# Second attention: softmax sums inverted on ScalarE, heads normalised one step later on VectorE

### What does this kernel compute?

```python
    q = jnp.einsum('bsd,hde->bhse', queries, Wq)
    k = jnp.einsum('bsd,hde->bhse', keys, Wk)
    v = jnp.einsum('bsd,hde->bhse', values, Wv)
    scores = jnp.einsum('bhqe,bhke->bhqk', q, k) / math.sqrt(HD)
    mask = pos[None, :] > valid_lens[:, None]
    scores = jnp.where(mask[:, None, None, :], jnp.float32(-1000000.0), scores)
    attn = jax.nn.softmax(scores, axis=-1)
    out = jnp.einsum('bhqk,bhke->bhqe', attn, v)
    out = out.transpose(0, 2, 1, 3).reshape(queries.shape[0], queries.shape[1], H * HD)
    return out @ Wo
...
x = x + jnp.tanh(g_xattn[0]) * _L0_xattn_ref(_layernorm(x), ctx_1024, ...)
x = x + jnp.tanh(g_ffn[0]) * _L0_ffn_ref(_layernorm(x), ...)
x = x + jnp.tanh(g_xattn[1]) * _L1_xattn_ref(_layernorm(x), ctx_1024, ctx_1024, mask_B_ik0, ...)
x = x + jnp.tanh(g_ffn[1]) * _L1_ffn_ref(_layernorm(x), ...)
```

### What does the change do?

In the second attention the reciprocal of the softmax sums is no longer one VectorE instruction (L736) but two ScalarE activations, Ln from PSUM and then Exp with scale -1, placed behind the exponential of tile t-1, for tile t-2. VectorE's normalisation of the heads stood at the end of step t for tile t-1; now it stands for tile t-2 between the maxima and the differences of tile t. The addition of the router bias follows it there, for tile t-5 in place of t-4, and VectorE's loop has one step more.

```diff
--- before.py
+++ after.py
@@ -693,7 +693,7 @@
             s = att
             for i in range(TPB):
                 stats_a_dve(dve, i)
-            for t in range(0, NT + 4):
+            for t in range(0, NT + 5):
                 i = one(t - 3)
                 if i is not None and i >= DVE_NORMS:
                     dve.wait_ge(s.xo, NT + i)
@@ -706,6 +706,19 @@
                         scores = ps[:, 2 * half:2 * half + 2, 0:HG * NKEY].rearrange("p g (h k) -> p g h k", k=NKEY)
                         nc.vector.tensor_reduce(mx[:, h].rearrange("p (g h) -> p g h", g=2), scores, AX.X,
                                                 ALU.max).then_inc(s.max, 1)
+                i = one(t - 2)
+                if i is not None:
+                    dve.wait_ge(s.rec, NT + 2 * i + 2)
+                    if i >= 2:
+                        dve.wait_ge(s.mixed, i - 1)
+                    nc.vector.tensor_tensor(heads_t[:, i % 2, :], heads_ps, sums_rec[:, :], ALU.mult
+                                            ).then_inc(s.normed, 1)
+                i = one(t - 5)
+                if i is not None:
+                    dve.wait_ge(s.logit, NT + i + 1)
+                    nc.vector.tensor_tensor(logits[:, i, :], logit1_ps, rb[:, 1, :], ALU.add).then_inc(s.logit_out, 1)
+                i = one(t)
+                if i is not None:
                     if i >= 1:
                         dve.wait_ge(s.exp, NT + i)
                     for half in range(2):
@@ -730,19 +743,6 @@
                     nc.vector.bn_aggr(mv[:, 4 + i % 4, :], stats[:, 2 + i % 2, :]).then_inc(s.mv_b, 1)
                 for i in STATS_A.get(t, ()):
                     stats_a_dve(dve, i)
-                i = one(t - 1)
-                if i is not None:
-                    dve.wait_ge(s.pv, NT + i + 1)
-                    nc.vector.reciprocal(sums_rec[:, :], sums_ps).then_inc(s.rec, 1)
-                    dve.wait_ge(s.rec, NT + i + 1)
-                    if i >= 2:
-                        dve.wait_ge(s.mixed, i - 1)
-                    nc.vector.tensor_tensor(heads_t[:, i % 2, :], heads_ps, sums_rec[:, :], ALU.mult
-                                            ).then_inc(s.normed, 1)
-                i = one(t - 4)
-                if i is not None:
-                    dve.wait_ge(s.logit, NT + i + 1)
-                    nc.vector.tensor_tensor(logits[:, i, :], logit1_ps, rb[:, 1, :], ALU.add).then_inc(s.logit_out, 1)
 
         def rstd_rows(act, b):
             s = att
@@ -767,6 +767,15 @@
                     if i >= 2:
                         act.wait_ge(s.turned, 2 * NT + N_TURNS * (i - 1))
                     nc.scalar.activation(expd[i % 2][:, :], sub[:, :], ACT.Exp, scale=LAYERS[1].scale).then_inc(s.exp, 1)
+                i = one(t - 2)
+                if i is not None:
+                    act.wait_ge(s.pv, NT + i + 1)
+                    act.wait_ge(s.logit_out, NT + below(t - 5))
+                    if i >= 1:
+                        act.wait_ge(s.normed, NT + i)
+                    nc.scalar.activation(sums_rec[:, :], sums_ps, ACT.Ln).then_inc(s.rec, 1)
+                    act.wait_ge(s.rec, NT + 2 * i + 1)
+                    nc.scalar.activation(sums_rec[:, :], sums_rec[:, :], ACT.Exp, scale=-1.0).then_inc(s.rec, 1)
                 i = one(t - 3)
                 if i is not None:
                     act.wait_ge(s.mv_b, NT + i + 1)
```

### What does the profiler show before the change?

One profiled execution on the slowest core, in us unless ns is written; L12 is line 12 of the kernel. 1 busy time (PEld: TensorE's weight loads), 2 busy tenths in 40 slices (PEclk: granted clock), 3 DMA queues, 4 the chain that ended last, 5 costly groups with the idle time before them and its releaser, 6 DMA issues.

```text
span 444.4 us, 9072 instructions
## 1 busy us (share of the span) xinstructions
PE 334.8 (75%) x3044; PEld 279.3 (63%) x3044; DVE 276.2 (62%) x741; ACT 189.8 (43%) x494; POOL 213.4 (48%) x222
## 2 busy tenths in 40 slices
PE   2978999834998998749999999524967687587920
PEld 1546788723998898526776766312957586586910
DVE  1489999865445346358999999585534344344416
ACT  3555777632222213126777787260322232222304
POOL 0285778405466674382332320024666666666623
PEclk9997999965999999959999999755899889889875
DMA  6792000000111110293000000000111111111135
GB/s 211 303 360 58 12 19 26 24 18 25 31 38 40 49 43 32 68 336 95 13 14 21 13 15 14 20 1 23 44 36 46 44 43 44 41 44 41 44 111 198
DMA packets 19358, 29.52 MB, mean 66 GB/s; under 512 B 4349, under 2 KB 11313, under 8 KB 19185
## 3 DMA queue, kind: packets, MB, share of 16 engines
q1 hardware_dynamic: 14625, 19.75, 13.5%
q0 software_dynamic: 3968, 8.13, 5.6%
q10 hardware_dynamic: 720, 1.05, 0.7%
HBM read 21.71 MB, written 7.21 MB: 65 GB/s over the span
## 4 chain that ended last, share of the span: by engine, by line
PE 51%; DVE 11%; issue 11%; POOL 9%; DMA 7%; another core or an unknown queue 5%; ACT 3%; SPq 2%; DVEq 0%; POOLq 0%; ACTq 0%
PE ps L1162 18%; PE ps L1171 10%; PE ps L844 5%; PE ps L911 3%; PE ps L907 3%; POOL work L558 3%; POOL xn L569 2%; DMA base<-y_scratch 2%; DMA b_down<-in_b 2%; PE ps L1152 2%; PE ps L862 2%; POOL xo L553 2%; PE ps L1082 2%; DVE score_mat L1211 2%
## 5 line engine op out<-in xcount | busy, mean ns | idle before, releaser
L1162 PE MATMUL ps<-xg_t,score_mat 128*128 128x128 f32 x680 | 95.4, 293 | 30.9 <-DVE score_mat L1211 16.8
L1162 PEld LDWEIGHTS ps<-xg_t,score_mat 128*128 128x128 f32 x680 | 88.0, 206 | 36.1 <-ACT xg_t L1183 25.6
L1110 POOL DMA_INDIRECT y_scratch<-y_out,ids_put x62 | 64.1, 1034 | 56.8 <-DVE y_out L1236 24.0
L1103 POOL DMA_INDIRECT xg<-xn_scratch,ids_get x62 | 62.6, 1009 | 28.3 <-issue 18.4
L1171 PE MATMUL ps<-w_down,work 128*128 x496 | 69.6, 287 | 1.2 <-ACT work L1195 1.0
L1171 PEld LDWEIGHTS ps<-w_down,work 128*128 128x128 f32 x496 | 64.4, 203 | 1.5 <-issue 1.5
L1183 ACT COPY xg_t<-ps 128x128 f32<-128x128 f32 x62 | 16.3, 264 | 99.8 <-PE ps L1152 76.0
L1226 DVE TENSOR_TENSOR work<-ps,b_up 128x512 f32<-128x512 f32 x39 | 26.9, 690 | 39.9 <-remote 21.9
L1220 DVE TENSOR_TENSOR work<-ps,work 128x512 f32<-128x512 f32 x23 | 15.9, 690 | 35.2 <-PE ps L1162 18.2
L1211 DVE COPY score_mat<-shared 128x512 f32 (+1 forms) x62 | 32.6, 529 | 6.0 <-issue 6.0
L1189 ACT ACTIVATE work<-ps 128x512 f32<-128x512 f32 x23 | 13.8, 598 | 41.4 <-PE ps L1162 20.7
(11 more groups left out here) (189 smaller groups left out, 660.3 us busy)
## 6 DMA issues: line engine op xcount, KB each, us to landing
shared<-in_w SPq DMA_DIRECT2D x1, 4096.0 KB, 19.3
xn_scratch<-xo SPq DMA_DIRECT2D x32, 64.0 KB, 1.6
shared<-in_w SPq DMA_DIRECT2D x1, 2048.0 KB, 9.9
base<-y_scratch SPq DMA_DIRECT2D x6, 256.0 KB, 4.1
res<-in_x SPq DMA_DIRECT2D x1, 1024.0 KB, 7.3
xg<-xn_scratch,ids_get POOLq DMA_INDIRECT x62
y_scratch<-y_out,ids_put POOLq DMA_INDIRECT x62
k_sb<-in_const SPq DMA_DIRECT2D x1, 628.5 KB, 8.4
```

What stands on the lines that cost most here:

```text
L1103: pool.indirect_dma_start(xg[:, t % ROWS_RING, :], None, xn_dram, bass.IndirectOffsetOnAxis(ap=ids_get[:, t:t + 1].bitcast(U32), axis=0)). ...
L1110: pool.indirect_dma_start(y_dram, bass.IndirectOffsetOnAxis(ap=ids_put[:, j:j + 1].bitcast(U32), axis=0), y_out[:, j % ROWS_RING, :], None ...
L1162: last = nc.tensor.matmul(bank[:, c % 4 * P:(c % 4 + 1) * P], w_slot[:, q, c * P:(c + 1) * P], xg_t[:, q, :], start=True, stop=True)
```

### What were the times without the change?

| | |
|---|---|
| time, median of three runs | 444.92 us (444.68 to 447.97) |
| profiled execution | 446.46 us, span 444.4 us |
| mean granted TensorE clock | 0.877 of full speed |
| 245 to 265 us (second attention), busy of 20.00 us | PE 19.89, DVE 19.48, ACT 15.86, POOL 6.28; granted clock 1.00 |
| reciprocal L736 | 0.92 to 0.96 us each |
| first tile's scores (L862) | end at 200.19 us (199.44 + 0.75) |
| scores of tiles 2 and 15 (L859) start at | 204.79 and 270.87 us |
| last instruction of the stage on VectorE (L745) starts at | 286.46 us |

### What happened to the run time?

New time over old: 1.0285, so slower.

Over ten runs of each kernel, the changed one takes 457.9 us (454.65 to 461.19) and the one before 445.29 us (442.35 to 447.97). The ratio is 1.0285, with a 95% interval of 1.0239 to 1.0331. The profiled execution has a span of 457.4 us against 444.4, with a mean granted clock of 0.882 against 0.877. Every ratio in this document leaves out runs that fell in the chip's slower state (one of the ten with the normalisation ahead of the maxima, at 453.55 us).

What follows compares the result with a forecast made beforehand. The prediction took a 5.87 us loop of scores, maxima, normalisation, mix and rest of TensorE's step to bound the second attention. Adding 10.2 us over thirteen steps and 2 us at the end, 444.9 + 12 gave 457.0 us (452.5 to 461.5).

Steps and rivals of the forecast that it cites:

- The steady step: Second attention: scores, maxima, normalisation, mix and rest of TensorE's step form a 5.87 us loop; thirteen steps grow by 10.2 us.
- Every step takes 5.20 us: Second attention before the change: 5.20 us between score matmuls, VectorE packed, TensorE stopping at the mix in each step.
- ScalarE has room: Second attention: ScalarE can take two short activations in place of VectorE's 0.92 us reciprocal, which is ready before the maxima end.
- The end of the stage: Last steps: ScalarE's reciprocal precedes the layer norm's rstd, holding up VectorE's layer norms ahead of the normalisation; 2 us more.
- Where TensorE loses the time: Second attention: TensorE's mix closes the loop, standing behind maxima and normalisation, with 3.13 us from mix to next scores.
- The clock: TensorE: gaps may cost some clock on top of the forecast sum; no size given.
- strongest way to the other side: Second attention: the maxima do not hold the mix back, the step falls to TensorE's 4.99 us, the kernel to about 443 us.

### Why the change cost 12.6 us, and why the prediction held

The prediction was 457.0 us (452.5 to 461.5); 457.9 us were measured, against 445.29 before. The loop in the steady step, which carries 10.2 of its 12 us, is shown by the two kernels told of next; the 2 us for the end of the stage came out in size, but the reason given for them covers about half.

The main cause is the new place of the normalisation, behind the maxima of the current tile. It closes a loop in every step: the scores must end, VectorE takes their maxima, then normalises the heads of the tile two back; TensorE stands at the mix matmul until that is done, and has more than half of its step still to do before the next scores. Summed over the thirteen steps from tile 2 to tile 15, the weight load of the mix was idle for 1.4 us before the change and 11.8 us after it, and these steps went from 66.08 to 76.54 us. With the normalisation put ahead of the maxima and the reciprocal left on ScalarE, the thirteen steps took 64.77 us, and the kernel as long as before the change (ratio 0.9991, 0.9955 to 1.0027). With the reciprocal put back on VectorE and the normalisation left behind the maxima, the kernel took 1.0282 times as long (1.0223 to 1.034), as with the whole change (1.0285, 1.0239 to 1.0331). So for the kernel as a whole the place explains the loss, and the engine alone leaves the time as it was: it gained 1.31 us in the thirteen steps and lost 1.53 at the end of the stage.

Point by point:

- **The steady step.** The prediction added 0.84 us for the scores, 0.06 to the start of the maxima, 1.41 for these, 0.43 from normalisation to mix and 3.13 from mix to the next scores: 5.87 us. Measured in one step: scores at 234.56, maxima at 235.48, normalisation at 236.90, mix at 237.33, next scores at 240.45, which is 0.92 + 1.42 + 0.43 + 3.12 = 5.89 us. The growth of the thirteen steps was forecast as 10.2 us and measured as 10.46.
- **"Every step takes 5.20 us" before.** This held for five of the thirteen steps (scores from 224.87 to 250.88). The four ahead of them took 4.88 to 5.13 us; the four behind them, in which VectorE takes no first-norm statistics any more, took 5.00. Nor did TensorE wait ahead of the mix in every step, as the prediction says: in all thirteen that wait came to 1.4 us. The sum didn't suffer, as it took the thirteen steps from their measured 66.08 us, but the gain to be had from a lighter VectorE was smaller than this sentence lets one think: 1.2 us (66.08 less thirteen times the 4.99 us given for TensorE alone), so that the kernel would have taken 443.7 us and not the 443 that the prediction gives for this case.
- **ScalarE has room.** The two activations took 278 and 309 ns on average, and the reciprocal was ready 1.6 us before its use. The chain that ended last has no line of ScalarE in the stretch looked at. The Trainium skill, "ScalarE: Activation LUTs", section "What ACT_TABLE_LOAD costs", gives 186 ns + 0.833 ns per element for an activation with immediate scale and bias; an estimate from that page is 293 ns for 128 elements, and the trace agrees within 6%. Its section "Table sets: the hidden batching unit" says that one set holds both exp and ln, so that going from one to the other loads nothing; the trace agrees, with no table load between 190 us and the end of the stage at 299.54.
- **The end of the stage.** The prediction gave 2 us, because the rstd that VectorE's own layer norms wait for now comes behind the reciprocal on ScalarE, and these layer norms stood ahead of the normalisation. The stretch from the last scores to the routing went from 15.80 to 17.88 us, 2.08 more. With only these layer norms put behind the normalisation it took 15.71 us in one trace, so their place matters. But with the reciprocal back on VectorE, so that no rstd stands behind it on ScalarE, the stretch still took 16.81 us: 1.07 of the 2.08 us went, and the 1.01 us left belong to the new order on VectorE, for which the prediction had no term. So its reason covers about half, as far as one trace of each kernel can tell, and that the whole came to 2 us is in part luck. How the 1.01 us divide between tile 15's maxima, which now stand ahead of a normalisation, and the layer norms, which stood behind it before, no run separates.
- **Where TensorE loses the time.** The mix was named as the place. With only the mix moved, behind the query projection and the third turn on TensorE, the ratio fell from 1.0285 to 1.0139 (1.0061 to 1.0216) and the step from 5.89 to 5.42 us.
- **The clock.** The prediction left room for a lower clock from TensorE's gaps. It did not come: in the thirteen steps the granted clock, 1.00 (2.4 GHz) before, was 1.00 after too, although TensorE went from 65.48 us busy of 66.08 to 66.81 of 76.54. In the 16 to 18 us from the last scores to the routing it fell from 0.91 to 0.88, and in all that follows it rose from 0.79 to 0.81; that stretch grew by 0.13 us.

The prediction's strongest way to the other side was that the maxima do not hold back the mix and the step falls to TensorE's own 4.99 us. It did not happen with the change, but it is what the kernel with the normalisation ahead of the maxima does: 5.00 us in the step looked at. It still gained nothing as a whole, since its 1.31 us in the steps were given back at the end of the stage, which took 17.33 us against 15.80. There a layer norm of VectorE waited 1.54 us for ScalarE's rstd, and the normalisation behind it started 7.25 us after the last scores, against 6.20 us before the change.

The Trainium skill, "Perfetto Trace Analysis", section "Identifying the Most-Contended Engine", advises to find the engine with the highest occupancy and to optimise that first, and for TensorE to go by MFU (its share of peak arithmetic) and its weight loads. By busy time and weight loads, between 245 and 265 us of the kernel before this names VectorE (19.48 of 20 us busy, weight loads 14.31), which is the engine that the change relieves. The runs show both halves of it: relieved with the order kept, VectorE let the step fall to 5.00 us; relieved with the normalisation behind the maxima, it fell to 12.66 us busy of the same 20 and the step grew to 5.89. The same page's section "Optimization Strategy" asks for the gaps on the engine and what ends them, and with that the trace agrees: the 0.69 us wait at the mix, ended by the normalisation, is as long as the step's growth of 0.69 us (5.89 less the 5.20 of a step of 230 to 235 us).

### What carries over to other kernels?

Before moving an instruction on an in-order engine, ask what it will now stand behind, and who is waiting for its result: here VectorE lost 11.3 us of work in thirteen steps, and they took 10.46 us longer, since one 0.28 us instruction went behind two that need the current tile's scores. Take the step's length from the closed loop, as the sum of start-to-start distances, and not from the busy share. And when work goes to another engine, look at the pipeline's last steps as well, where other results queue up behind the new work: here 2.08 us, about half of which went when the reciprocal left ScalarE again.

### What did the runs show of the hardware?

A reciprocal of 128 x 128 floats costs VectorE 0.94 us on average, against 0.29 us for a multiplication of the same size in which PSUM is read too. As Ln and Exp on ScalarE it takes less time from end to end: 0.64 us from the start of Ln to the start of the normalisation that uses it (237.87 to 238.51, with the normalisation ahead of the maxima), where VectorE needed 0.96 us from the reciprocal to the normalisation (230.75 to 231.71).
